# Attention keys tiled at multiples of 128, and the weight transposes regrouped into six items over three banks

### What is the reference?

```python
h = tok(x)                                  # (4, 37, 256)
h = concatenate([h, txt], axis=1)           # (4, 549, 256)
n = layernorm(h)
q, k, v = (einsum('ntc,hdc->nhtd', n, w) for w in (w_q, w_k, w_v))   # 16 heads of 64
a = einsum('nhtd,nhsd->nhts', q, k) / 8
a = softmax(where(causal, -inf, a), axis=3)
h = h + einsum('nhts,nhsd->nthd', a, v).reshape(4, 549, 1024) @ w_o
n = layernorm(h)
h = h + moe(n)                              # 8 experts of width 512, the best 2 of them per token
```

### What does the change do?

Keys are now tiled as 128, 128, 128, 128, 37 (`KSTART`, `KSIZE`) while queries keep their tiles, and V is stored by the key tiles. The transposes of a pass are six items (three groups, each with two heads), which take three banks in turn: `turned[0]`, `turned[1]` and `y_first`. Group 0 holds key tile 0, group 1 key tiles 1 and 3, group 2 key tile 2 and ten narrow matmuls (`EDGE` = 37 columns) that bring the last 37 queries' side of each tile. All turned weights of a pair now stay in SBUF at places of their own. Score tile 1 loses its padding to 256 columns. On VectorE the masks of lower tiles are issued ahead of the reciprocals of higher ones; ScalarE splits expert weights before the exponentials rather than after; the lower half of an expert piece is written over its raw form.

```diff
+KSTART = [128 * j for j in range(NT)]
+KSIZE = [min(128, T - 128 * j) for j in range(NT)]
+EDGE = T - KSTART[-1]
+TGROUPS = [(0,), (1, 3), (2,)]
-NTURN = NT
+NTURN = 3
+        turn_banks = [turned[0], turned[1], y_first]
...
-                        parts = [(0, HT), (HT, TP)] if wide else [(0, max(n, 256) if i else n)]
+                        parts = [(0, HT), (HT, TP)] if wide else [(0, n)]
...
-                    def turn_p(b, p, j):
+                    def turn_p(b, p, group):
                         for h in range(2):
-                            pe.wait_ge(turn_done[h], 1 + at_pair * NTURN + j)
-                            for i in reversed(range(max(j, 1), NT)):
...
+                            item = 2 * group + h
+                            into = turn_banks[item % 3]
...
+                            elif item == 2:
+                                pe.wait_ge(y_done, 1 + at_pair)
+                            elif item >= 3:
+                                pe.wait_ge(turn_done[(item - 3) % 2], 1 + at_pair * NTURN + (item - 3) // 2 + 1)
+                            for j in TGROUPS[group]:
+                                for i in reversed(range(j + 1, NT)):
...
+                                    mm = nc.tensor.transpose(
+                                        into[:, at + (i - j - 1) * 128:at + (i - j) * 128],
+                                        prob[:, p % 2, h, P_AT[i] + KSTART[j]:P_AT[i] + KSTART[j] + 128],
+                                        ident[:, :])
+                            if group == NTURN - 1:
+                                pe.wait_ge(norm_done, (at_pair + 1) * len(BY_POOL))
+                                for k in range(NT):
+                                    mm = nc.tensor.matmul(
+                                        into[0:EDGE, at + k * EDGE:at + (k + 1) * EDGE],
+                                        prob[0:rows, p % 2, h, P_AT[j] + KSTART[j]:P_AT[j] + KSTART[j] + EDGE],
+                                        ident[0:rows, rows - EDGE:rows], start=True, stop=True)
...
                     def weigh(b, p, j):
-                            mm = nc.tensor.matmul(y_text[64 * h:64 * h + 64, at:512], v[0:SIZE[j], j, cols],
-                                                  probT[0:SIZE[j], j % 2, h, 0:512 - at],
+                            mm = nc.tensor.matmul(y_text[64 * h:64 * h + 64, lo - T0:512], v[0:KSIZE[j], j, cols],
+                                                  probT(h, j, lo - KSTART[j], T - KSTART[j]),
...
 # TensorE, order of a pass
                             turn_p(b, p, 1)
-                            turn_first(b, p)
                             weigh(b, p, 0)
-                            for j in range(NT):
-                                if more:
-                                    scores(fr, nxt, NT - 1 - j)
-                                if j + 2 < NT:
-                                    turn_p(b, p, j + 2)
-                                if j + 3 < NT:
-                                    weigh(b, p, j + 1)
-                                elif j + 2 > NT - 1:
-                                    weigh(b, p, j)
+                                scores(fr, nxt, 4)
+                            turn_p(b, p, 2)
+                                scores(fr, nxt, 3)
+                                scores(fr, nxt, 2)
+                            weigh(b, p, 1)
+                            weigh(b, p, 2)
+                            weigh(b, p, 3)
+                                scores(fr, nxt, 1)
+                            weigh(b, p, 4)
                             weigh_first(b, p)
+                                scores(fr, nxt, 0)
...
 # ScalarE, order of a pass
+                            if more and nxt:
+                                upper_qk(fr, "Q", nxt)
                             if p:
                                 take_y(b, p - 1)
...
                             take_turned(b, p, 1)
-                            take_first(b, p)
-                            for j in range(NT):
-                                if j + 2 < NT:
-                                    take_turned(b, p, j + 2)
-                                if more:
-                                    expo(fr, nxt, NT - 1 - j)
                             if not last:
                                 split_upper(b, p)
+                                expo(fr, nxt, 4, (0,))
+                            take_turned(b, p, 2)
+                                expo(fr, nxt, 4, (1,))
+                                for i in DOWNWARD[1:]:
+                                    expo(fr, nxt, i)
...
 # VectorE, order of a pass
-                            for j in range(NT):
-                                if more:
-                                    masked(fr, nxt, NT - 1 - j)
-                                if j + 2 < NT:
-                                    take_turned(b, p, j + 2)
-                                if more and j + 3 < NT:
-                                    shares(b, p + 1, NT - 1 - j)
+                                masked(fr, nxt, 4)
+                            take_turned(b, p, 2)
+                                masked(fr, nxt, 3)
+                                shares(b, p + 1, 4)
+                                masked(fr, nxt, 2)
+                                shares(b, p + 1, 3)
+                                masked(fr, nxt, 1)
+                                masked(fr, nxt, 0)
                                 shares(b, p + 1, 2)
                                 norm_one(b, p + 1)
                                 shares(b, p + 1, 1)
```

More of the change, by code:

```diff
@@ L42 @@
 P_LEN = P_AT[-1] + TP
+KSTART = [128 * j for j in range(NT)]
+KSIZE = [min(128, T - 128 * j) for j in range(NT)]
+EDGE = T - KSTART[-1]
+KSPAN = T + EDGE
+KBACK = KSPAN - 128
+TGROUPS = [(0,), (1, 3), (2,)]
 NTOK = B * T
@@ L173, in fusion_block_kernel @@
             x2T = sb("x2T", [128, CC, TP])
-            shared = sb("shared", [128, 3328])
+            shared = sb("shared", [128, NT * KSPAN + 1024])
             es_hi = sb("es_hi", [128, 2, 512], F32R)
-            es_lo = sb("es_lo", [128, 2, 512], F32R)
             whi, wlo = (w[:, :].rearrange("p (m c n) -> p m c n", m=3, c=CC) for w in (weights_a, weights_b))
@@ L183, in fusion_block_kernel, with probT @@
             prob = sb("prob", [128, 2, 2, P_LEN])
-            probT = shared[:, 0:2048].rearrange("p (a h n) -> p a h n", a=2, h=2)
-            es_raw = shared[:, 2048:3072].rearrange("p (a n) -> p a n", a=2)
-            probT0 = sb("probT0", [T0, 2, T0])
+            es_raw = shared[:, NT * KSPAN:NT * KSPAN + 1024].rearrange("p (a n) -> p a n", a=2)
+            def probT(h, j, lo, hi):
+                at = KSPAN * j if h == 0 else T + KBACK * (NT - 1 - j)
+                return shared[0:KSIZE[j], at + lo:at + hi]
+            edges = [shared[:, 0:NT * KSPAN].rearrange("p (k n) -> p k n", k=NT)[:, :, 0:EDGE],
+                     shared[:, T:T + NT * KBACK].rearrange("p (k n) -> p k n", k=NT)[:, :, 0:EDGE]]
             yT = sb("yT", [128, NPAIR, TP])
@@ L245, in fusion_block_kernel @@
             wo_hi, wo_lo, yhi_done, ylo_done = (sem(n) for n in ("wo_hi", "wo_lo", "yhi_done", "ylo_done"))
-            first0_ready, first0_done = sem("first0_ready"), sem("first0_done")
+            edge_zero = sem("edge_zero")
             start = Frame(FIRST, 0, 1, 0, values_apart=True)
@@ L341, in store_piece @@
                         sp.wait_ge(es_lo_done, n + 1)
-                        for half, t in enumerate((es_hi, es_lo)):
-                            sp.dma_start(wsplit[half, e, k], t[:, n % 2, :].bitcast(F32)
-                                         ).then_inc(es_out[n % 2], 16)
+                        for half, t in enumerate((es_hi[:, n % 2, :].bitcast(F32), es_raw[:, n % 2, :])):
+                            sp.dma_start(wsplit[half, e, k], t).then_inc(es_out[n % 2], 16)
                     def store_batch(b):
@@ L358, in _ @@
                     for dst in (x2rows, ysum):
-                        sp.dma_start(dst[0:SPARE, :], es_lo[:, 0, 0:C].bitcast(F32)).then_inc(zero_out, 16)
+                        sp.dma_start(dst[0:SPARE, :], es_hi[:, 0, 0:C].bitcast(F32)).then_inc(zero_out, 16)
                     sp.wait_ge(zero_out, 32)
@@ L377, in _ @@
                     nc.gpsimd.memset(logit[:, :, :], 0.0).then_inc(logit_zero, 1)
-                    nc.gpsimd.memset(es_lo[:, 0, 0:C].bitcast(F32), 0.0).then_inc(zero_made, 1)
+                    nc.gpsimd.memset(es_hi[:, 0, 0:C].bitcast(F32), 0.0).then_inc(zero_made, 1)
                     nc.gpsimd.memset(ident[:, :], 1.0).then_inc(ident_made, 1)
@@ L410, in split_lower @@
                     def split_lower(b, p):
-                        if p == 0:
-                            pool.wait_ge(zero_out, 32)
                         for k in range(2):
                             pool.wait_ge(es_hi_done, (b * NPAIR + p) * 2 + k + 1)
```

(131 more changed lines are left out.)

2 lines of the change are left out of this document (removed).

### What did one profiled run look like?

One profiled execution on the slowest core, in us unless ns is written; L12 is line 12 of the kernel. 1 busy time (PEld: TensorE's weight loads), 2 busy tenths in 40 slices (PEclk: granted clock), 3 DMA queues, 4 the chain that ended last, 5 costly groups with the idle time before them and its releaser, 6 DMA issues. The chain is left out here.

```text
span 948.6 us, 19393 instructions
## 1 busy us (share of the span) xinstructions
PE 854.0 (90%) x5952; PEld 652.3 (69%) x5952; DVE 540.0 (57%) x1562; ACT 432.6 (46%) x1188; POOL 384.0 (40%) x460
## 2 busy tenths in 40 slices
PE   4999999989999998999999999998079998999992
PEld 3766666777666686666668767747078887888882
DVE  2776666745666664666767566645643443444441
ACT  2357767505767631777671466751003322223220
POOL 1045646303646420556550233421153444455541
PEclk9999999999999997999999999989558999999997
DMA  9503232311233311232421000001782666543334
GB/s 223 158 2 121 81 134 91 101 61 39 98 125 99 113 57 61 68 123 79 134 82 59 21 2 2 1 1 45 259 288 46 178 178 178 146 88 59 55 47 115
DMA packets 57346, 90.52 MB, mean 95 GB/s; under 512 B 5974, under 2 KB 27080, under 8 KB 57192
## 3 DMA queue, kind: packets, MB, share of 16 engines
q1 hardware_dynamic: 49176, 78.16, 25.1%
q0 software_dynamic: 8064, 11.02, 6.9%
HBM read 53.11 MB, written 37.68 MB: 96 GB/s over the span
## 5 line engine op out<-in xcount | busy, mean ns | idle before, releaser
L406 POOL TENSOR_TENSOR prob<-prob,share 128x549 f32<-128x549 f32 (+4 forms) x288 | 188.1, 676 | 296.2 <-DVE share L910 292.0
L716 ACT ACTIVATE prob<-prob,low 128x549 f32<-128x549 f32 (+4 forms) x320 | 169.2, 530 | 29.0 <-DVE low L904 26.2
L904 DVE CUSTOM_DVE_ANT_0 prob<-work,mask 128x552 f32<-128x552 f32 (+4 forms) x320 | 133.1, 459 | 38.9 <-PE work L544 33.9
L564 PE MATMUL turned<-ident,prob 128*128 128x128 f32 (+1 forms) x896 | 138.1, 285 | 4.3 <-DVE shared L928 2.0
L593 PE MATMUL y_text<-shared,v_mem 37*64 37x512 f32 (+4 forms) x640 | 133.2, 494 | 0.0
L564 PEld LDWEIGHTS turned<-ident,prob 128*128 128x128 f32 (+1 forms) x896 | 99.9, 136 | 34.0 <-issue 22.8
L726 ACT ACTIVATE shared<-turned 37x512 f32<-37x512 f32 (+4 forms) x160 | 74.6, 466 | 91.1 <-PE turned L564 90.0
L1210 POOL DMA_INDIRECT ysum<-yb,row x42 | 66.5, 1583 | 109.3 <-DMA ysum<-yb,row 87.5
L544 PEld LDWEIGHTS work<-qk_hi 64*128 64x128 f32 (+1 forms) x384 | 34.1, 171 | 91.4 <-DVE low L904 43.7
L864 DVE TENSOR_TENSOR qk_lo<-work,qk_hi 128x552 fp32r<-128x552 f32 x64 | 46.9, 732 | 85.3 <-ACT qk_hi L697 85.3
L481 PE MATMUL work<-xhi,weights_a 128*128 128x276 f32 x256 | 81.7, 319 | 11.7 <-issue 6.9
(11 more groups left out here) (190 smaller groups left out, 1809.0 us busy)
## 6 DMA issues: line engine op xcount, KB each, us to landing
ring<-wsplit SPq DMA_DIRECT2D x16, 1536.0 KB, 9.3
wsplit<-es_hi SPq DMA_DIRECT2D x48, 256.0 KB, 2.1
wsplit<-es_lo SPq DMA_DIRECT2D x48, 256.0 KB, 2.4
shared<-_L_ffn_kernel_gating_EDF SPq DMA_DIRECT2D x16, 256.0 KB, 2.8
shared<-in_L_ffn_kernel_up_EDF SPq DMA_DIRECT2D x16, 256.0 KB, 2.9
shared<-in_L_ffn_kernel_down_EFD SPq DMA_DIRECT2D x16, 256.0 KB, 2.9
out<-ysum SPq DMA_DIRECT2D x1, 2196.0 KB, 8.9
acc<-in_txt SPq DMA_DIRECT2D x4, 512.0 KB, 8.8
```

The lines of the kernel that those rows point to most:

```text
L406: nc.gpsimd.tensor_tensor(rows, rows, share[0:SIZE[i], p % 2, i, h:h + 1].to_broadcast([SIZE[i], SEEN[i]]), ALU.mult).then_inc(norm_done, 1)
L564: mm = nc.tensor.transpose(turned[h][0:SIZE[j], at:at + 128], prob[:, p % 2, h, P_AT[i] + START[j]:P_AT[i] + START[j] + SIZE[j]], ident[:, :])
L716: nc.scalar.activation(rows, rows, ACT.Exp, scale=-1.0, bias=low[0:SIZE[i], p % 2, i, h:h + 1], accum_out=total[0:SIZE[i], p % 2, i, h:h + ...
L904: nc.vector.tensor_tensor_reduce(dst, src, m, 1.0, 3.0e38, ALU.add, ALU.min, low[rows, p % 2, i, h:h + 1]).then_inc(unit_free, 1)
```

### What were the times without the change?

| what | value |
|---|---|
| median of three runs | 950.25 us |
| profiled execution: its time / its span | 950.31 us / 948.6 us |
| TensorE matmul busy (PE) | 854.0 us, 90% |
| VectorE busy (DVE) | 540.0 us, 57% |
| ScalarE busy (ACT) | 432.6 us, 46% |
| GpSimd busy (POOL) | 384.0 us, 40% |
| mean granted TensorE clock | 0.945 of full speed |
| turning transposes, L564 | 896 instructions, 138.1 us |
| weighing by V, L593 | 640 instructions, 133.2 us |
| multiplication by the shares on POOL, L406 | 288 instructions, 188.1 us |

### What was expected?

TensorE bounds the 14.58 us pass before; after the change a loop through scores, exponentials and GpSimd should bind at 13.9 to 14.3 us. Saving 0.5 us over 31 passes gives 16 us, hence 934 us, range 910 to 948 us.

### What happened to the run time?

Change in run time: +13.5%.

The changed kernel takes 1079.62 us, the median of four runs (1073.91 to 1080.27), against 949.8 us before. The ratio is 1.1348, with a 95% interval of 1.1302 to 1.1394. The profiled execution took 1079.6 us, its span 1077.8 us; the mean granted TensorE clock fell from 0.945 to 0.858.

The account below looks back on a forecast made before the run.

Parts of the forecast that it names:

- TensorE's saving of 0.8 to 1.2 us a pass: TensorE, each pass: about 1.8 us of work and waiting removed, near 1.0 us added, leaving 0.8 to 1.2 us.
- the eight transposes fewer: TensorE, each pass: eight of 28 transposes go, claimed to save 1.2 us with overlap.
- The weighings: TensorE, each pass: 364 of 1,792 weighing columns go, claimed to save 0.6 us.
- The ten narrow matmuls: TensorE, each pass: ten replace two, at most 1.5 us and, overlapped, near 1.0 us more than before.
- the three savings put into the sum: TensorE, each pass: fewer transposes, no wait for VectorE's copy (0.15 us), fewer weighing columns; together about 1.8 us.
- Score tile 1 without its padding: TensorE, scores: dropping this tile's padding was counted as nothing.
- The second loop: Scores, mask, exponential, reciprocal, GpSimd's multiplications, turn: close behind TensorE before, then the bound at 13.9 to 14.3 us.
- The strongest way to slower: Narrow matmuls and unpadded tile outweigh removed work, delayed reciprocal holds GpSimd: 14.9 us passes, 960 us; slower had chance 0.11.

### Why was the prediction wrong?

The prediction was 934 us, with a range of 910 to 948, and 0.11 for slower; the change measured 1079.62 us against 949.8 us. The forecast fails at a term that its sum does not have: the new place of ScalarE's split of expert weights. The sum had a term for TensorE's work in a pass (one pair of heads) and one for the loop from scores through exponentials and GpSimd's multiplications back to the transposes, and none for the split, though the order of ScalarE's queue was part of the diff.

**The main cause, shown.** ScalarE splits two expert-weight pieces in each pass of three of the four batches. The change put that split ahead of the exponentials. GpSimd makes the lower halves of the same pieces, and does so behind the multiplications that need those exponentials; the pieces are stored after that, and the next ones are loaded into the same place after the store. That closes a ring: each pass had to wait for the transfers that the multiplications of the pass before had held up, and passes went from 14.6 us to about 20.4 us (19.2 to 22.8 us). With the split alone put back behind the exponentials the kernel took 952.7 us. With the split left early and GpSimd's lower halves queued ahead of its multiplications, it took 951.31 us. With the split alone moved early in the kernel before, it took 1070.7 us. Three edits of a few lines, two that open the ring and one that closes it, and each moves the time by 120 to 130 us.

**How it could have been read beforehand.** The timeline of the kernel before shows the ring still open (the split, GpSimd's lower half, a store and the load of the second of the next two pieces):

```profile
288.14 1.13 ACT L743 ACTIVATE es_hi<-shared 128x512 fp32r<-128x512 f32 x2
289.36 2.51 POOL L416 TENSOR_TENSOR es_lo<-shared,es_hi 128x512 fp32r<-128x512 f32 x2
...
294.20 0.43 SPq L343 DMA_DIRECT2D wsplit<-es_lo  x1
...
297.73 0.33 SPq L331 DMA_DIRECT2D shared<-in_L_ffn_kernel_up_EDF  x1
```

The second load is issued 9.6 us after the split began, and such a load takes 2.9 us to land by the page's list of transfers; the next split came at 302.74, with about 2 us to spare. Split, lower half, stores and loads thus fill 12.5 us of a 14.6 us pass. Placing the split ahead of the exponentials puts into that chain all that lies between them and the lower half: the exponentials, the reciprocal and the multiplications, which last from 297.41 to 303.95 in that trace. 12.5 us and 6.5 us or more do not fit into a pass of 14.6 us.

**What the fallen clock cost.** TensorE stopped once in each such pass, and its granted clock fell to 0.50 there. The stretch behind one stop, from the weighing to the end of the Q projection, took 7.82 us (310.22 to 318.04) at 0.50; the same instructions took about 4.5 us of work at full clock in the last batch, whose passes have no splits. But the pass did not grow by that difference, because the ring set its length. In the kernel before with the split alone moved, passes at a mean clock of 0.92 took 20.1 to 20.5 us and passes at 0.74 took 20.9 to 21.6 us: a better clock mostly made TensorE's stop longer (4.78 us of idle time in a pass of 20.50 us at 0.92, 2.56 us in one of 21.57 us at 0.74). In the changed kernel the second and third pass of the first batch, at 0.83 and 0.84, took 20.56 and 20.24 us; those of the second batch, at 0.75, took 20.36 and 20.54 us. So of the 6 us that such a pass loses, some 5 us are the ring's, and about 1 us is the clock's. This is read from passes whose clock happened to differ; no run changed the clock alone.

**TensorE's saving of 0.8 to 1.2 us a pass** came out, but its terms did not. In the batch without splits TensorE's busy time per pass fell from 14.08 to 13.18 us, or by 0.9 us. By the steps between starts, the eight transposes fewer gave 0.8 us where 1.2 us was reckoned. The weighings gave 1.0 us (from 3.77 to 2.77 us) where 0.6 us was reckoned; the row that this was taken from gives 0.7 us. The ten narrow matmuls took 1.2 us, 1.0 us more than the two that they replaced (0.19 us), as reckoned; yet the price came from the row of another matmul, a weighing of the first tokens (0.31 us). And the three savings put into the sum (1.2, 0.15 and 0.6 us) make 1.95 us, not 1.8 us. That the total was right is in part luck: the errors nearly cancel. Score tile 1 without its padding cost and gave next to nothing, as said.

**The second loop becomes the bound.** Beside TensorE the prediction had a loop of small steps: scores, mask, exponential, reciprocal, GpSimd's multiplications, and the next pass's transposes. It was to become the bound of the pass; apart from the ring this was right, and its size was a little short. From the scores to GpSimd's start 4.4 to 5.0 us were expected; it is 5.2 us, against 3.9 us before. The loop was to take 13.9 to 14.3 us; it takes 14.44 us in the batch without splits, and 14.55 us where the split is put back. Of the 1.35 us by which GpSimd starts later, 0.88 us are the mask that was put ahead of the reciprocal: with that pair of lines exchanged, and the split behind the exponentials, the kernel took 936.85 us and its passes 13.87 us. So without the ring the change would still not have given the 16 us that were forecast: a loop of 14.55 us against passes of 14.58 us before is no gain, and in the last batch 14.44 us against 14.08 us is a loss of 0.36 us a pass.

**The strongest way to slower**, narrow matmuls and a delayed reciprocal at 960 us, named the wrong cause: with these two left in and the split alone put back, the time is where it was (952.7 us).

Left open: 4.6 us more ahead of the first pass. They stay for the most part with the split put back (3.6 us), so they belong to another part of the change; that was not tried.

### What carries over to other kernels?

In these traces an instruction that waits holds up all that stands behind it in its engine's queue: the exponentials came only after a split that had waited 3.38 us for its load. So before moving one, follow its input back through the other engines' queues, transfers included, and see whether the chain comes back to something that now stands behind it. If it does, the ring can set the length of the pass: here 20.5 us, in which the busiest engine worked for 16.7 us. And where one engine's work was just made shorter, look at the loop of small steps beside it: here an order of two VectorE lines was worth 16 us, as much as all that was expected of the change.

### What did the runs show of the hardware that was not expected?

A stop of 3.7 us in the changed kernel cost TensorE its clock: granted 1.00 before it (304.00 to 306.50 us), 0.50 at its end, and 0.50 through the next 7.8 us, in which TensorE was busy, to 318.0 us. The way back was not always as long. In the kernel before with the split alone moved, a stop ended at 328.01 us; the clock was 0.50 there and 1.00 again from 332 us. At that kernel's next stop the clock was still 1.00 after TensorE had done nothing from 345 to 348 us, and 0.50 only when it was busy again (349 to 350 us). Waits of 1.0 us in the changed kernel with the split put back left it at 1.00 in most passes.

Score tile 1 with 166 columns instead of 256 took nearly as long: its pairs of matmuls follow each other at 0.11 us (709.85 to 709.96 us in the changed kernel), those with 256 columns at 0.12 us (285.11 to 285.23 us in the kernel before).
